# Two transposes of a software-pipelined attention stage change places, with the ScalarE copies and VectorE passes that follow them

## The chip, the cores and the metric

One Trainium2 chip, one of its cores. The metric is the device time of one execution in microseconds (us), as the median of several executions. TensorE is called PE here (its weight loads PEld), VectorE DVE, ScalarE ACT, GpSimd POOL and the DMA-issuing SyncE SP.

## The reference, cut to what matters

Thirty-two sequences of 256 tokens and width 256 pass through four gated residual steps:

```python
x = x + tanh(g_xattn[0]) * xattn0(layernorm(x), ctx, ctx)    # 16 heads, dot-product attention
x = x + tanh(g_ffn[0])   * ffn0(layernorm(x))                # ternary weights, low-rank side path, relu^2
x = x + tanh(g_xattn[1]) * align(ctx, layernorm(x))          # pairwise distances, DTW path, scatter-add
x = x + tanh(g_ffn[1])   * ffn1(layernorm(x))                # quantised activations, gelu

def ffn0(x):       # h = bitlinear(x, w_fc) + gate * (x @ v.T @ fast_b.T @ u.T)
    r = maximum(h, 0.0)
    return bitlinear(r * r, w_proj)

def distances(a, b):          # a: a context sequence, b: a normalised x sequence
    return sqrt(maximum(sum(a*a)[:, None] + sum(b*b)[None, :] - 2.0 * (a @ b.T), 0.0))
```

The change lies in the stage that makes the first two steps and the distances `a @ b.T` of the third.

## The kernel before

The program has three phases that follow each other: `attention_phase` (both steps of layer 0, and the distances of the alignment), `alignment_phase` (the dynamic program over the distance rows and its backtrack), and `last_layer_phase`. The change is in the first alone.

`attention_phase` works on one sequence (a "batch", two tiles of 128 tokens) at a time, in a software pipeline. One iteration `i` carries several batches at different depths: batch `i+2` (`a`) is turned and projected to queries and keys, batch `i+1` (`s`) gets its first scores and row maxima, batch `i` its second scores, exponentials and values, batch `i-1` (`z`) its output projection and the first layer of the feed-forward step, batch `i-2` (`y`) the second layer, the residual and the distance products. With 32 batches the iterations run from -4 to 33; `y` and `z` are both there in 31 of them, and `s` too in 30.

Each engine has its own list of work for an iteration, written out by hand, and goes through it strictly in order. The engines meet only at semaphores: a function that needs data or a free buffer begins with waits (`w(name, count)`). So an operation late on one engine holds back everything that stands behind it in the list of that engine.

What the change touches, for one iteration:

- PE, `turn_half(y)` (line 529): one transpose of `hpart` (the halves of the squared norms of `y`) into `B_LOW[:, 0]`. It waits for DVE's `y_low(y)`, which has then read the bank before (`yTl`, line 961).
- PE, `turn_xh2(z)` (line 357): four transposes of `xh2`, the normalised `x1` of batch `z`, which DVE's `ln2(z)` makes (line 942, `xh<-x`).
- PE, `products(y)` (lines 538 to 543): for each of two tiles six matmuls of context and turned `y`, and a seventh (`wb<-hrows,ones`, line 543) that adds the halves.
- PE, `low_rank(z)` (lines 550, 551): four matmuls on `x2h` and `x2l`, the two parts of the turned `xh2`. It waits for both.
- ACT, `half_copy(y)` (line 763, two small copies into `hrows`), `xh2_copy(z)` (line 753, `x2h`), `distance(y)` (line 792, `dd`, reads the products), `low_copy(z)` (line 757, `lowt`).
- DVE, `low_half(z)` (line 1007, `x2l`), `low_rank_half(z)` (line 1013, `lowt`), and `low_squares(z, k)` (line 1002, `r2l`), which waits for ACT's `square(z, k)` (line 778, `r2h`) and POOL's square (line 1147, `r`).
- PE, `fc(z, 0)` (lines 567 to 571), the first layer. Its bank is that of the products, so it waits for `distance(y)`.
- PE, `max_transpose(s)` (line 474), which waits for all sixteen row maxima of DVE (line 1033, `nmax`).

The waits of these functions that the profile's rows have to be read with:

```python
# PE
if t == 0: w("half_cp", b.n + 1)                      # products(y), before the first matmul of line 543
w("x2T_cp", b.n + 1), w("x2_low", b.n + 1)            # low_rank(z)
w("dist", b.n), w("vw_cp", b.n + 3)                   # fc(z, 0), with x2T_cp and x2_low
w("maxed", NH * (b.n + 1), NH * NB)                   # max_transpose(s)
w("maxed", NH * b.n + h - 1, NH * NB)                 # scores1(s), head h
# ACT
w("ab_mm", b.n + 1)                                   # distance(y)
w("low_mm", b.n + 1)                                  # low_copy(z)
```

Of the kernel before, what the change touches and what calls it, by code (L numbers as in the profile page):

```python
# [103 lines left out]
def attention_phase(nc, io, scr):  # L104
# [3 lines left out]
    with ExitStack() as ctx:  # L108
# [125 lines left out]
        def there(b):  # L234
            return not isinstance(b.n, int) or 0 <= b.n < NB
# [114 lines left out]
        def _(pe):  # L350
# [176 lines left out]
            def turn_half(b):  # L527
                w("halves", b.n + 1), w("x1_res", b.n + 2), w("y_low", b.n + 1), w("low_low", b.n + 1)
                pe.transpose(B_LOW[:, 0, 0:P], hpart[:].rearrange("p t r -> p (t r)"), ident[:])\
                    .then_inc(e["half_t"], 1)  # L530
# [43 lines left out]
            def iteration(i):  # L574
                s, a, z, y = i.off(1), i.off(2), i.off(-1), i.off(-2)
                if there(a):
                    turn_x(a)
                if there(s):
                    scores1(s, 0, 2)
                if there(a):  # L580
                    keys(a)
                if there(z):
                    turn_on(z)
                first = at(i, -1)
                if first:
                    turn_proj(0), turn_proj(1)
                if there(y):
                    proj(y, 0)
                if there(s):
                    scores1(s, 2, 4)  # L590
                if first:
                    turn_proj(2), turn_proj(3)
                if there(i):
                    scores2(i, 0, 2)
                if there(y):
                    proj(y, 1)
                if there(s):
                    scores1(s, 4, 6)
                if first:
                    spread_scale()  # L600
                if there(i):
                    scores2(i, 2, 4)
                if there(z):
                    out_proj(z)
                if there(i):
                    scores2(i, 4, 6)
                if there(a):
                    queries(a)
                if there(i):
                    scores2(i, 6, 8)  # L610
                if there(s):
                    values_proj(s)
                if there(y):
                    turn_y(y)
                if there(s):
                    scores1(s, 6, 8)
                if first:
                    turn_fc(0, W_B, 3), turn_low(0, W_C, 4)
                if there(i):
                    values(i, 0)  # L620
                    scores2(i, 8, 10)
                if there(y):
                    turn_half(y)
                if there(z):
                    turn_xh2(z)
                if there(y):
                    products(y)
                if there(z):
                    low_rank(z)
                if there(i):  # L630
                    scores2(i, 10, 12)
                if there(s):
                    scores1(s, 8, 10)
                if first:
                    turn_fc(1, W_B, 5), turn_low(1, W_C, 6)
                if there(i):
                    turn_o(i, 0)
                if there(z):
                    fc(z, 0)
                if there(i):  # L640
                    scores2(i, 12, 14)
                if there(s):
                    scores1(s, 10, 12)
                if first:
                    turn_fc(2, W_B, 7), turn_fc(3, W_C, 8)
                if there(z):
                    fc(z, 1)
                if there(i):
                    scores2(i, 14, 16)
                if there(s):  # L650
                    scores1(s, 12, 14)
                if there(z):
                    fc(z, 2)
                if there(s):
                    scores1(s, 14, 16)
                if there(i):
                    values(i, 1)
                if there(s):
                    max_transpose(s)
                if there(z):  # L660
                    fc(z, 3)
                if there(i):
                    turn_o(i, 1)
# [3 lines left out]
        def _(act):  # L667
# [74 lines left out]
            def copy_group(b, half):  # L742
                w("av_mm", 2 * b.n + half + 1, 2 * NB)
                w("o_t", 2 * (b.n - 1) + half + 1, 2 * NB)
                act.activation(osb[:, 2 * half:2 * half + 2, :], oacc[:], ACT.Copy).then_inc(e["o_cp"], 1)
# [5 lines left out]
            def xh2_copy(b):  # L751
                w("xh2_t", b.n + 1), w("fc_mm", 4 * b.n, 4 * NB)
                act.activation(x2h[:], B_XH2[:], ACT.Copy).then_inc(e["x2T_cp"], 1)
# [41 lines left out]
            def iteration(i):  # L795
                s, a, ct, z, y = i.off(1), i.off(2), i.off(3), i.off(-1), i.off(-2)
                if there(a):
                    xT_copy(a)
                if there(y):
                    square(y, 3)  # L800
                if there(a):
                    kh_copy(a)
                if there(z):
                    onT_copy(z)
                if there(a):
                    middle_part(a, "k_rem", kr, kp, "k_parts_mid")
                if there(z):
                    ctx_squares(z)
                if there(i):
                    exps(i, 0, 4)  # L810
                if there(z):
                    products_high(z)
                first = at(i, -1)
                if first:
                    put_proj(0), put_proj(1), put_proj(2), put_proj(3)
                if there(i):
                    exps(i, 4, 6)
                if there(a):
                    qh_copy(a)
                if there(i):  # L820
                    exps(i, 6, 8)
                if there(s):
                    values_copy(s)
                if there(y):
                    yT_copy(y)
                if there(a):
                    middle_part(a, "q_rem", qr, qp, "q_parts_mid")
                if there(i):
                    copy_group(i, 0)
                if there(y):  # L830
                    half_copy(y)
                if there(z):
                    xh2_copy(z)
                if there(i):
                    exps(i, 8, 10)
                if there(y):
                    distance(y)
                if there(z):
                    low_copy(z)
                if there(i):  # L840
                    exps(i, 10, 12)
                if there(ct):
                    ctx_high(ct)
                if there(z):
                    relu(z, 0)
                if there(i):
                    exps(i, 12, 14)
                if there(z):
                    square(z, 0)
                    relu(z, 1)  # L850
                if there(i):
                    exps(i, 14, 16)
                if there(z):
                    square(z, 1)
                    relu(z, 2)
                    square(z, 2)
                if there(i):
                    copy_group(i, 1)
                if there(z):
                    relu(z, 3)  # L860
                if first:
                    put_fc(wfcT[:, 0, 0:512], W_B, 7)
                    put_fc(low2[:, 0:512], W_C, 8)
                    put_fc(wfcT[:, 0, 512:1024], W_B, 9)
                    put_fc(low2[:, 512:1024], W_C, 10)
                    put_fc(wfcT[:, 1, 0:512], W_B, 11)
                    put_fc(wfcT[:, 1, 512:1024], W_C, 12)
# [3 lines left out]
        def _(v):  # L871
# [174 lines left out]
            def iteration(i):  # L1046
                s, a, nx, z, y = i.off(1), i.off(2), i.off(3), i.off(-1), i.off(-2)
# [36 lines left out]
                    v.tensor_scalar(ln_v[:, c], ln_mv[:, c, 1], EPS, None, ALU.add).then_inc(e["ln_var"], 1)  # L1084
                if there(a):
                    q_remainder(a)
                if there(z):
                    w("ln_rstd", norms(i, 2), 2 * NB + 5)
                    ln2(z)
                if there(y):  # L1090
                    y_low(y)
                if there(s):
                    maxima(s, 6, 8)
                if there(z):
# [12 lines left out]
                    low_squares(z, 0)  # L1107
                if there(s):
                    maxima(s, 12, 14)
                if there(s):  # L1110
                    maxima(s, 14, 16)
                if there(z):
                    low_squares(z, 1)
                if there(s):
                    split_max(s)
                if there(z):
                    low_squares(z, 2)
# [859 lines left out]
```

## Time and profile before

| what | value |
|---|---|
| three executions | 1766.41, 1769.40 and 1769.34 us, median 1769.34 |
| the profiled execution | 1766.41 us; its span, first to last instruction, is 1764.6 us |
| PE busy | 1340.7 us (76% of the span), 11430 matmuls |
| DVE busy | 1496.3 us (85%) |
| ACT busy | 1138.9 us (65%) |
| POOL busy | 639.5 us (36%) |
| mean granted PE clock | 0.876 of full speed |

The attention phase ends near 1064 us of the span, the alignment near 1400 us. The shares of the table are averages over these phases, which have different limits. A matmul's busy time is that of a pipelined instruction: two that follow each other overlap, so gaps on PE are read from the distance of the starts and not from the idle time.

### The profile page before, as it was taken

To read this page: it belongs to the slowest core of one execution; us is meant where nothing else is said; L and a number is where in the kernel's file an instruction comes from. 1 tells how busy PE (TensorE), PEld (TensorE's weight loads), DVE (VectorE), ACT (ScalarE), POOL (GpSimd) and SP (SyncE) were. 2 spreads that over 40 slices of the span, in tenths; PEclk is the share of its full clock that TensorE was granted. 3 is DMA by queue.
4 is the path that set the end of the run, shared out by engine and by line. 5 is a ranking of instruction groups with operands and counts; after the bars stand their busy time and mean duration, and the time that the engine had idled before them with its cause. 6 is when DMAs were issued, how large, how long until landed. Compare 5 with 4: busy or idle time off the path is not lost. (4 is left out here: it accounts for less than half of the span.)

```text
span 1764.6 us, 37315 instructions
## 1 busy us (share of the span) xinstructions
PE 1340.7 (76%) x11430; PEld 1068.1 (61%) x11461; DVE 1496.3 (85%) x4194; ACT 1138.9 (65%) x2399; POOL 639.5 (36%) x1094
## 2 busy tenths in 40 slices
PE   4799999999999999999999962323321005888996
PEld 3578888888888988888898752000000003666664
DVE  6778888888888888888888745999998998999995
ACT  3567777777777777777777642433334004999997
POOL 3333343434334343433433223000000004777885
PEclk8999999999999999999999996555555557999999
DMA  6454544545454454545444212222210003232221
GB/s 178 118 148 120 158 129 135 148 117 154 119 156 129 135 149 118 155 120 152 129 141 129 75 25 84 52 61 60 61 32 3 0 0 102 75 95 90 90 85 43
DMA packets 322941, 179.55 MB, mean 102 GB/s; under 512 B 93793, under 2 KB 318193, under 8 KB 322802
## 3 DMA queue, kind: packets, MB, share of 16 engines
q1 hardware_dynamic: 322802, 178.07, 36.1%
q8 instruction: 42, 0.69, 0.2%
q14 instruction: 97, 0.79, 0.2%
HBM read 122.91 MB, written 50.33 MB: 98 GB/s over the span
## 5 line engine op out<-in xcount | busy, mean ns | idle before, releaser
L1033 DVE TENSOR_REDUCE nmax<-s 128x2 f32<-128x512 f32 x512 | 328.2, 684 | 7.2 <-PE s L467 3.6
L740 ACT ACTIVATE pts<-s 128x512 f32<-128x512 f32 x512 | 278.6, 603 | 47.8 <-PE s L484 47.7
L1147 POOL TENSOR_TENSOR r<-rl 128x512 f32<-128x512 f32 x128 | 133.4, 1042 | 190.5 <-DVE r2l L1002 108.5
L467 PE MATMUL s<-kst,qst 96*128 96x256 bf16 x1024 | 163.6, 275 | 17.8 <-DMA qst<-q_parts_dram 9.8
L484 PE MATMUL s<-qst,kst 128*128 128x256 bf16 x1024 | 157.5, 275 | 5.9 <-ACT pts L740 5.0
L1425 PE MATMUL gate<-diag,one 128*128 128x512 f16 x35 | 21.3, 608 | 171.7 <-DVE left L1516 171.7
L567 PE MATMUL wb<-x2l,wfcT 128*128 128x256 f32 x512 | 143.6, 302 | 0.7 <-ACT dd L792 0.7
L770 ACT ACTIVATE rl<-wb,fscl 128x256 f32<-128x256 f32 x256 | 109.6, 492 | 46.1 <-PE wb L571 46.1
L568 PE MATMUL wb<-x2h,wfcT 128*128 128x256 f32 x512 | 132.7, 281 | 0.0
L433 PE MATMUL wb<-wprT,r2l 128*128 128x256 f32 x512 | 129.6, 292 | 2.8 <-DVE r2l L1002 2.8
L1541 DVE SCALAR_TENSOR_TENSOR hop<-iota,path,steps 32x256 f32<-32x256 f32 x255 | 120.7, 473 | 12.3 <-DMA steps<-step 3.4
L499 PE MATMUL oacc<-pts,vw 128*32 128x256 f32 x2048 | 123.8, 382 | 0.6 <-ACT pts L740 0.6
L434 PE MATMUL wb<-wprT,r2h 128*128 128x256 f32 x512 | 123.9, 281 | 0.0
L1425 PEld LDWEIGHTS gate<-diag,one 128*128 128x128 f16 x35 | 3.7, 105 | 189.0 <-DVE left L1516 175.4
L467 PEld LDWEIGHTS s<-kst,qst 96*128 96x128 bf16 x1024 | 88.5, 98 | 44.8 <-DVE nmax L1033 21.7
L1002 DVE TENSOR_TENSOR r2l<-r,r2h 128x512 fp32r<-128x512 f32 x128 | 88.0, 687 | 28.7 <-POOL r L1147 22.1
L1717 ACT ACTIVATE apart<-iota,mid 128x256 f32<-128x256 f32 x64 | 28.7, 508 | 124.3 <-DVEq L1923 118.9
L484 PEld LDWEIGHTS s<-qst,kst 128*128 128x128 bf16 x1024 | 83.6, 98 | 37.4 <-issue 13.4
L1361 ACT ACTIVATE rows_r<-rows_r 32x8 f32<-32x8 f32 x102 | 22.0, 216 | 123.0 <-DVE rows_r L1503 122.2
L1503 DVE TENSOR_TENSOR_SCAN rows_r<-best,rows_r,rows_d 128x64 f32<-128x64 f32 x280 | 99.4, 355 | 0.1
L433 PEld LDWEIGHTS wb<-wprT,r2l 128*128 128x128 f32 x512 | 97.3, 190 | 3.4 <-DVE r2l L1002 3.0
L567 PEld LDWEIGHTS wb<-x2l,wfcT 128*128 128x128 f32 x512 | 97.0, 189 | 2.1 <-issue 1.2
(304 smaller groups left out, 4548.4 us busy)
## 6 DMA issues: line engine op xcount, KB each, us to landing
kst<-k_parts_dram SPq DMA_DIRECT2D x384, 64.0 KB, 2.6
qst<-q_parts_dram SPq DMA_DIRECT2D x384, 64.0 KB, 2.4
k_parts_dram<-kp SPq DMA_DIRECT2D x32, 384.0 KB, 5.3
q_parts_dram<-qp SPq DMA_DIRECT2D x32, 384.0 KB, 3.1
xin<-in_x_dram SPq DMA_DIRECT2D x32, 256.0 KB, 3.1
cT_raw<-in_ctx_T_dram SPq DMA_DIRECT2D x32, 256.0 KB, 5.6
xres<-in_x_dram SPq DMA_DIRECT2D x32, 256.0 KB, 4.6
cin<-in_ctx_dram SPq DMA_DIRECT2D x32, 256.0 KB, 4.8
```

The source lines that it names most:

```text
L433: pe.matmul(B_PROJ[:, t, :], r2l[:, f, t * P:t * P + P], wprT[:, f, :], start=(f == 0), stop=False)
L434: last = pe.matmul(B_PROJ[:, t, :], r2h[:, f, t * P:t * P + P], wprT[:, f, :], start=False, stop=(f == FT - 1))
L467: last = pe.matmul(s1[h % 2][:, t, :], qst[b.p][0:MAXROW, h, t * P:t * P + P], kst[b.p][0:MAXROW, h, :], start=True, stop=True)
L484: last = pe.matmul(s2[h % 2][:, t, :], kst[b.p][:, h, t * P:t * P + P], qst[b.p][:, h, :], start=True, stop=True)
L499: last = pe.matmul(oacc[HW * j:HW * j + HW, g % 2, :], vw[b.p][:, t, HPG * g + j, :], pt[(HPG * g + j) % (2 * HPG)][:, t, :], start=(t == ...
L567: pe.matmul(B_FC[k][:, j, :], wfcT[:, c, f * P:f * P + P], x2l[:, c, :], start=(c == 0), stop=False)
L568: pe.matmul(B_FC[k][:, j, :], wfcT[:, c, f * P:f * P + P], x2h[:, c, :], start=False, stop=False)
L740: act.activation(pt[h % (2 * HPG)], s2[h % 2][:], ACT.Exp).then_inc(e["expd"], 1)
L770: last = act.activation(rl[:, k % 2, j, :], B_FC[k][:, j, :], ACT.Relu, scale=fscl[:, 2 * k + j:2 * k + j + 1])
L1033: v.tensor_reduce(nmax[:, T * h:T * h + T], s1[h % 2][:], AX.X, ALU.max, negate=True)\
L1147: pool.tensor_tensor(r2[:], rl[:, k % 2], rl[:, k % 2], ALU.mult)\
L1541: ch.link(v.scalar_tensor_tensor(hop[:], iota[:], path[:, i + 1:i + 2], steps[:, i, :], ALU.is_le, ALU.mult, accum_out=path[:, i:i + 1]))
```

## The change

On PE, `turn_xh2(z)` now stands before `turn_half(y)`. On ACT, `xh2_copy(z)` stands before `half_copy(y)`, and `low_copy(z)` before `distance(y)`. On DVE, `y_low(y)` stands before the wait for the reciprocal root and `ln2(z)`, and `low_squares(z, 1)` before `maxima(s, 14, 16)`. No instruction is added, removed or altered, and no buffer or semaphore.

```diff
@@ PE, iteration @@
                     scores2(i, 8, 10)
+                if there(z):
+                    turn_xh2(z)
                 if there(y):
                     turn_half(y)
-                if there(z):
-                    turn_xh2(z)
-                if there(y):
                     products(y)
                 if there(z):
                     low_rank(z)
@@ ACT, iteration @@
                     copy_group(i, 0)
+                if there(z):
+                    xh2_copy(z)
                 if there(y):
                     half_copy(y)
-                if there(z):
-                    xh2_copy(z)
                 if there(i):
                     exps(i, 8, 10)
+                if there(z):
+                    low_copy(z)
                 if there(y):
                     distance(y)
-                if there(z):
-                    low_copy(z)
                 if there(i):
                     exps(i, 10, 12)
@@ DVE, iteration @@
                     q_remainder(a)
+                if there(y):
+                    y_low(y)
                 if there(z):
                     w("ln_rstd", norms(i, 2), 2 * NB + 5)
                     ln2(z)
-                if there(y):
-                    y_low(y)
                 if there(s):
                     maxima(s, 6, 8)
@@ DVE, further down @@
                 if there(s):
                     maxima(s, 12, 14)
+                if there(z):
+                    low_squares(z, 1)
                 if there(s):
                     maxima(s, 14, 16)
-                if there(z):
-                    low_squares(z, 1)
-                if there(s):
                     split_max(s)
```

## Rows read from the trace of the kernel before

**Rows 1.** Busy time by stretch: stretch, length, PE, PEld, DVE, ACT, POOL, PEclk, DMA share, GB/s.

```profile
174.20:913.90 739.70, 738.56 (x7011) 644.31 (x7010) 626.99 (x1368) 562.12 (x1225) 291.19 (x408) 1.00 0.48 137
500.00:530.73 30.73, 30.71 (x295) 26.81 (x294) 26.11 (x59) 23.41 (x51) 12.12 (x18) 1.00 0.47 138
975.00:1064.00 89.00, 69.23 (x604) 58.16 (x603) 50.60 (x107) 51.87 (x116) 24.98 (x43) 0.96 0.18 49
```

**Rows 2.** PE in order of time, one iteration: start, length, line, tiles, count.

```profile
529.90 0.61 PE L484 MATMUL s<-qst,kst 128*128 128x256 bf16 x4
530.44 0.30 PE L529 MATMUL wb<-ident,hpart 128*128 128x128 f32 x1
530.58 0.61 PE L357 MATMUL wb<-ident,xh 128*128 128x128 f32 x4
530.95 0.37 PE L538 MATMUL wb<-yTl,cDh 128*128 128x256 f32 x1
...
531.73 0.28 PE L543 MATMUL wb<-hrows,ones 128*128 128x256 bf16 x1
...
532.56 0.28 PE L543 MATMUL wb<-hrows,ones 128*128 128x256 bf16 x1
532.83 0.36 PE L550 MATMUL wb<-x2h,low 128*128 128x256 f32 x1
...
533.27 0.28 PE L551 MATMUL wb<-x2l,low 128*128 128x256 f32 x1
533.39 0.61 PE L484 MATMUL s<-qst,kst 128*128 128x256 bf16 x4
533.84 0.60 PE L467 MATMUL s<-kst,qst 96*128 96x256 bf16 x4
...
534.64 0.36 PE L567 MATMUL wb<-x2l,wfcT 128*128 128x256 f32 x1
...
542.66 0.28 PE L474 MATMUL wb<-ident,nmax 128*32 128x128 f32 x1
```

**Rows 3.** PE in order of time, the last iteration of the phase.

```profile
1053.41 0.28 PE L543 MATMUL wb<-hrows,ones 128*128 128x256 bf16 x1
1053.45 0.36 PE L550 MATMUL wb<-x2h,low 128*128 128x256 f32 x1
```

**Rows 4.** DVE in order of time, the iteration of rows 2.

```profile
528.85 0.74 DVE L942 TENSOR_SCALAR xh<-x,ln_mv,ln_y 128x256 f32<-128x256 f32 x2 [0.19 <-POOL ln_y L1163]
529.50 0.69 DVE L961 TENSOR_TENSOR yTl<-wb,yTh 128x512 fp32r<-128x512 f32 x1
...
532.04 0.69 DVE L1007 TENSOR_TENSOR x2l<-wb,x2h 128x512 fp32r<-128x512 f32 x1 [0.66 <-issue]
...
539.13 1.28 DVE L1033 TENSOR_REDUCE nmax<-s 128x2 f32<-128x512 f32 x2
```

**Rows 5.** ACT in order of time, the same iteration.

```profile
530.78 0.55 ACT L763 ACTIVATE hrows<-wb 32x128 bf16<-32x128 f32 x2 [0.15 <-PE wb L529]
531.35 0.60 ACT L753 ACTIVATE x2h<-wb 128x512 fp32r<-128x512 f32 x1
531.85 1.08 ACT L740 ACTIVATE pts<-s 128x512 f32<-128x512 f32 x2
532.88 0.84 ACT L792 ACTIVATE dd<-wb,aa 128x256 f32<-128x256 f32 x2
533.62 0.38 ACT L757 ACTIVATE lowt<-wb 128x256 fp32r<-128x256 f32 x1
533.88 1.10 ACT L740 ACTIVATE pts<-s 128x512 f32<-128x512 f32 x2
...
536.10 0.84 ACT L770 ACTIVATE rl<-wb,fscl 128x256 f32<-128x256 f32 x2 [0.60 <-PE wb L571]
...
539.97 0.68 ACT L778 ACTIVATE r2h<-rl 128x512 fp32r<-128x512 f32 x1
```

**Rows 6.** PE's weight loads, the same iteration.

```profile
540.47 0.11 PEld L467 LDWEIGHTS s<-kst,qst 96*128 96x128 bf16 x2 [0.30 <-DVE nmax L1033]
```

More of the change, by code:

```diff
@@ L621, in iteration @@
                     scores2(i, 8, 10)
-                if there(y):
-                    turn_half(y)
                 if there(z):
@@ L626, in iteration @@
                 if there(y):
+                    turn_half(y)
                     products(y)
@@ L1109, in iteration @@
                     maxima(s, 12, 14)
-                if there(s):
-                    maxima(s, 14, 16)
                 if there(z):
@@ L1114, in iteration @@
                 if there(s):
+                    maxima(s, 14, 16)
                     split_max(s)
```

## The prediction

> **What bounds the kernel now.** I read the busy time by stretch first [rows 1]. In the steady part of the attention phase PE has a matmul in flight for 738.56 of 739.70 us, at the full clock, while DVE is busy for 626.99. In the single iteration of 30.73 us PE shows 30.71. So this phase is a row of matmuls nearly without a hole, and here only what opens or closes a hole on PE changes the time. The change is nothing but an order of work in this phase; the phases behind it are left as they are.
>
> A busy share so near to one hides holes, since pipelined matmuls overlap. The second view is therefore PE in order of time, read by the distance of the starts [rows 2], and held against a place where the same neighbours follow each other unhindered. That shows three holes in an iteration:
>
> - Ahead of `turn_half`: a block of four score matmuls takes 0.45 us from its start to that of the next group (533.39 to 533.84), but 0.54 where `turn_half` follows (529.90 to 530.44). Hole: 0.09. Its releaser is `yTl`, which ends at 529.50 + 0.69 = 530.19 [rows 4]; the transpose starts 0.25 after that.
> - Ahead of `low_rank`: 0.27 from the seventh product matmul (532.56) to it (532.83), against 0.04 for the same pair in the last iteration [rows 3]. Hole: 0.23. Its releaser is `x2l`, ending at 532.04 + 0.69 = 532.73, 0.10 before [rows 4].
> - Inside `scores1(s, 14, 16)`: a weight load held for 0.30 by `nmax` [rows 6], of which about 0.1 is the ordinary distance. Hole: about 0.19.
>
> The third view is ACT in order of time [rows 5]: what it does between `hrows` and the first `rl`, since four of the moved items stand there.
>
> **The change, step by step.** I carry the iteration of rows 2 forward from its last undisturbed matmul block, at 529.90.
>
> (a) `y_low` ahead of `ln2`. The wait of 0.19 for `ln_y` [rows 4] is now filled by `yTl`, which ends about 0.9 earlier. `ln2` then starts at about 529.17 and ends near 529.91. `turn_xh2` can start at 529.90 + 0.45 = 530.35, which leaves 0.4 even for a slow wait of 0.25. So the hole of 0.09 closes. DVE itself is about 0.3 ahead afterwards, but next waits for `x2h` anyway.
>
> (b) The two transposes and their copies. The four transposes start at 530.35, and a group of them lasts 0.61 (rows 2), of which the first old start distance was 0.01 long, so I take their end at 530.95. ACT started `hrows` 0.04 after the end of its transpose (530.44 + 0.30 to 530.78), so `x2h` runs from 530.99 and its successor may start 0.50 later (531.35 to 531.85): `half_copy` at 531.49, and with its 0.55 it ends at 532.04 [rows 5]. Before, it ended at 531.33. PE meanwhile: `turn_half` at 530.79, the products from 530.82, and 0.78 later (530.95 to 531.73) the matmul on `hrows`, at 531.60. It finds its data missing. The shortest release of PE by another engine is 0.06: `nmax` ends at 539.13 + 1.28 = 540.41 and PE loads at 540.47 [rows 4, 6]. So it goes at 532.10. New hole: 0.50. Behind it in PE's list stands everything, so nothing fills it. Before, the data was there 0.40 ahead of that matmul; that cover is used up.
>
> (c) `low_copy` ahead of `distance`. The second product group ends with its seventh matmul 0.83 later (531.73 to 532.56), at 532.93. `x2l` was released by `x2h`, now ending at 531.59 instead of 531.95; it ends near 532.37, so the hole of 0.23 closes and `low_rank` starts 0.04 on, at 532.97. Its last matmul ends 0.72 after its start (532.83 to 533.27 + 0.28), now 533.69. ACT has finished the exponentials by 533.1 and stands waiting until 533.73, although the products for `distance` are complete since 533.2. `low_copy` takes 0.26 to the next start (533.62 to 533.88), then `distance` its 0.84: it ends at 534.83, where it used to end at 532.88 + 0.84 = 533.72. `fc(z, 0)` writes the bank that `distance` reads. PE's natural arrival is 532.97 + 0.56 + 1.25 (532.83 to 533.39 and 533.39 to 534.64) = 534.78. With the release of 0.25 as for `turn_half`, which like `fc(z, 0)` has four waits before its first load, it starts at 535.08. New hole: 0.30, and between 0.11 (release 0.06) and 0.50 (a release of 0.45, were each of the loop's waits evaluated anew). PE is now 0.44 behind the old iteration. ACT's following exponentials are 0.84 late, but 0.60 of idle ahead of the first `rl` [rows 5] and the 0.44 by which `rl` itself is later take that in.
>
> The Trainium skill, "Perfetto Trace Analysis", section "Identifying Dependency Chains", says that an instruction which waits for several engines may have separate semaphore instructions put ahead of it. The two releases of this trace, 0.06 at a single wait and 0.25 at four, agree with that; taken at its word for `fc(z, 0)` it gives the same 0.30.
>
> (d) `low_squares(z, 1)` ahead of `maxima(s, 14, 16)`. It waits for `r2h` of `square(z, 1)`, which ended at 539.97 + 0.68 = 540.65 [rows 5] and follows the first layer, so at 541.09 now. DVE is done with `maxima(s, 12, 14)` by then and stands idle; before, it went on to the last two maxima. It releases 0.09 later (531.95 to 532.04, rows 4 and 5), works 0.61 on `r2l`, then 1.28 on the maxima: 541.18 + 0.61 + 1.28 = 543.07. `max_transpose` naturally arrives at 542.66 + 0.44 = 543.10. With a release of 0.06 the hole is 0.03; with 0.25 it is 0.22. It has three waits, and in the loop their counts are worked out from a register, so I take 0.22, and 0.47 as the far end. What the earlier `r2l` frees (`r` of POOL) is used only much later in the iteration, behind `rl` of `fc(z, 3)`, which PE sets: worth nothing.
>
> Sum for an iteration: -0.09 - 0.23 + 0.50 + 0.30 + 0.22 = +0.70 us. The third old hole stays, since its chain (`rl`, `r2h`, `r2l`, maxima) moves with PE. With 30 iterations in which all three batches are there: +21 us. On the profiled execution that is 1766.4 + 21 = 1787.4; the median of the three runs lies 2.9 above the profiled one, which would make 1790.3. I name 1789.
>
> **The rivals.** *Both orders swapped, nothing lost:* the change closes the holes of 0.09 and 0.23 and opens none. That needs `half_copy` to end 0.50 earlier than worked out, at 531.54, so the transposes and both copies of ACT would have to overlap more than any neighbouring pair in rows 5. Price: -0.32 x 30 = -10 us, 1757 to 1760. Against it stands the order of two in-order lists; for it, only that DVE is ahead. *Only the `hrows` hole counts:* the releases at `fc(z, 0)` and `max_transpose` turn out hidden. -0.32 + 0.50 = +0.18, 5.4 us, 1772 to 1775. For it: both margins in (c) and (d) are differences of a few tenths between long chains. *The change does nothing:* possible if another engine paced the phase, so that PE's holes float. DVE, the next one, has 112 us to spare in 739.70 [rows 1], so I see no such engine; 1766 to 1770. *The long releases:* with 0.50 in (c) and 0.47 in (d) the sum is +1.15, 34 us, 1801 to 1804. *The clock falls:* more and larger holes on PE could cost it its full clock of 2.4 GHz. In the run-out of the phase, 69.23 of 89 us busy, the granted clock is still 0.96 [rows 1], so holes of half a microsecond should not. Were a tenth of each iteration run at 1.2 GHz, it would cost 3 us each, 90 in all, 1856. The Trainium skill, "TensorE: Matmul & The Clock Gate", section "A second HAM failure mode: psum-queue depth-cycling", describes exactly such a loss from frequent short idles; this trace, with three short holes an iteration at a clock of 1.00, does not show it.
>
> **How the numbers follow.** The forecast with its own bounds (release times from 0.06 to 0.45) gets 0.78; only the `hrows` hole 0.08; nothing 0.03; the gain 0.05; the long releases 0.05; the clock 0.01. The lower bounds of (b), (c) and (d) give -0.32 + 0.50 + 0.11 + 0.03 = +0.32, 9.6 us, 1776 to 1779. The range runs from 1778 to 1799, which leaves out the far end of the long releases and the mild cases. Within 0.2% (3.5 us, about what a measurement of this kernel can tell from no change): 0.04. Faster: 0.05. Slower: 0.91.
>
> **What the changed profile would show.** (a) `turn_xh2` 0.45 after the start of the score block ahead of it, no hole there. (b) Before the first matmul on `hrows` a hole of about 0.5, with ACT's second `hrows` ending 0.06 before. (c) ACT idle about 0.6 ahead of `lowt`, the first matmul of `fc(z, 0)` 0.25 after the end of `dd`, `low_rank` 0.04 behind its neighbour. (d) DVE idle about 0.4 ahead of the second `r2l` of the iteration and PE late at `max_transpose`. An iteration of about 31.4 us instead of 30.73. Wrong would be: `hrows` ending before 531.6 in this iteration's terms, a DVE or ACT that paces the phase, or a release so unlike 0.06 and 0.25 that (c) and (d) vanish or double.

## The result, and the profile after

| | before | changed |
|---|---|---|
| median | 1769.37 us (1766.41 to 1770.3, 4 runs) | 1801.06 us (1799.01 to 1803.57, 4 runs) |
| ratio | | 1.0182, 95% interval 1.0163 to 1.0203 |
| profiled execution, span | 1764.6 us | 1800.1 us |

The change makes the kernel 31.7 us slower. Slower was forecast, with 1789 us; the measured time lies outside the range of 1778 to 1799. By the working of the prediction an iteration should have grown by 0.70 us; it grew by 1.17. Thirty times 1.17 is 35 us, and the two profiled executions are 35.5 us apart. The medians are 31.7 apart, since the profiled execution of before is the fastest of its four.

The busy time by stretch of the changed kernel (columns as in [rows 1]). The first stretch goes from the transposes that open an iteration to those that open the 23rd after it; the first stretch of [rows 1] spans 24 iterations in the same way.

```profile
178.09:913.87 735.78, 715.62 (x6718) 616.47 (x6717) 617.99 (x1311) 539.15 (x1174) 278.75 (x391) 1.00 0.46 132
593.90:625.85 31.95, 31.11 (x294) 26.82 (x293) 26.87 (x57) 23.43 (x52) 12.12 (x17) 1.00 0.46 132
```

735.78 / 23 = 31.99 us an iteration, against 739.70 / 24 = 30.82. The clock is 1.00 in both. PE, in whose busy time holes hardly showed before, now lacks 0.84 us in this one iteration. DVE is *busier*. In the long stretches, where an iteration has 57 passes in both kernels (1311 / 23 and 1368 / 24), they take 26.87 us an iteration (617.99 / 23) against 26.12 (626.99 / 24): some pass that does the same work has become longer. That is the first trace of what the prediction missed.

PE of the changed kernel in order of time; its lines answer to [rows 2].

```profile
610.13 0.61 PE L484 MATMUL s<-qst,kst 128*128 128x256 bf16 x4
611.02 0.66 PE L357 MATMUL wb<-ident,xh 128*128 128x128 f32 x4 [0.28 <-DVE xh L941]
611.51 0.27 PE L529 MATMUL wb<-ident,hpart 128*128 128x128 f32 x1
611.54 0.36 PE L538 MATMUL wb<-yTl,cDh 128*128 128x256 f32 x1
...
612.22 0.28 PE L540 MATMUL wb<-yTh,cDh 128*128 128x256 f32 x1
612.79 0.28 PE L543 MATMUL wb<-hrows,ones 128*128 128x256 bf16 x1 [0.30 <-ACT hrows L762]
...
613.63 0.28 PE L543 MATMUL wb<-hrows,ones 128*128 128x256 bf16 x1
613.67 0.36 PE L550 MATMUL wb<-x2h,low 128*128 128x256 f32 x1
...
614.22 0.61 PE L484 MATMUL s<-qst,kst 128*128 128x256 bf16 x4
...
615.78 0.35 PE L567 MATMUL wb<-x2l,wfcT 128*128 128x256 f32 x1
...
624.02 0.27 PE L474 MATMUL wb<-ident,nmax 128*32 128x128 f32 x1 [0.17 <-issue]
624.13 0.38 PE L567 MATMUL wb<-x2l,wfcT 128*128 128x256 f32 x1
```

Read by the distance of the starts:

- From the score block to the `xh` transposes 0.89 us, where 0.45 is undisturbed: a hole of 0.44, released by `xh` of DVE. The four transposes themselves take 0.49 to the next start, where 0.44 is undisturbed (565.87 to 566.31 in `only_b`, below): 0.05 more. This hole was not forecast.
- `hrows`: 1.25 from the first product (611.54 to 612.79), against 0.78 in [rows 2]: a hole of 0.47. Forecast 0.50.
- `low_rank` follows 0.04 behind its neighbour, as forecast: the old hole of 0.23 is closed.
- First layer: 1.56 from the scores (614.22 to 615.78) against 1.25: a hole of 0.31. Forecast 0.30.
- `max_transpose`: 8.24 from the first layer (615.78 to 624.02) against 8.02: 0.22. Forecast 0.22. The matmul behind it follows after 0.11, where the trace of before has 0.04 (542.66 to 542.70): 0.07 more.

Together 0.44 + 0.05 + 0.47 + 0.31 + 0.22 + 0.07 - 0.23, and -0.09 for the closed hole ahead of `turn_half`: +1.24 us. The iteration shown grew by 1.22 (30.73 to 31.95).

DVE and POOL around the new hole, changed kernel, in order of time; the DVE lines answer to the first two of [rows 4].

```profile
608.80 0.68 DVE L960 TENSOR_TENSOR yTl<-wb,yTh 128x512 fp32r<-128x512 f32 x1
609.40 1.57 DVE L941 TENSOR_SCALAR xh<-x,ln_mv,ln_y 128x256 f32<-128x256 f32 x2
610.89 1.28 DVE L1032 TENSOR_REDUCE nmax<-s 128x2 f32<-128x512 f32 x2
```

```profile
609.62 1.19 POOL L1129 TENSOR_TENSOR qp<-qr,qp 128x512 bf16<-128x512 f32 x1 [0.58 <-ACT qp L720]
```

The two `xh` passes of `ln2` take 1.57 us; in [rows 4] they take 0.74. Between the first and the second, POOL has started `qp<-qr,qp`, and the pair ends 0.16 after POOL's pass (609.62 + 1.19 = 610.81 to 609.40 + 1.57 = 610.97). The view of the tile `xh`, from 200 to 900 us, shows it for all iterations (nanoseconds, least/median/most):

```profile
L942 DVE TENSOR_SCALAR xh<-x,ln_mv,ln_y x46: 406/412/417, 220.4 to 898.6; 128x256 f32<-128x256 f32 x46
```

is the kernel before, and

```profile
L941 DVE TENSOR_SCALAR xh<-x,ln_mv,ln_y x44: 404/827/1255, 225.5 to 897.7; 128x256 f32<-128x256 f32 x44
```

the changed one: one pass of each pair unchanged, the other three times as long. Before, POOL started the same `qp` while DVE was already in the second `xh` pass or past it:

```profile
529.40 1.21 POOL L1131 TENSOR_TENSOR qp<-qr,qp 128x512 bf16<-128x512 f32 x1 [0.58 <-ACT qp L721]
```

(`xh` starts at 528.85 in [rows 4], its second pass 0.32 later.) The `yTl` pass then ran beside `qp`, reading PSUM, in an unchanged 0.69. The change put the pass that is held where one that is not had been.

The kernel before has the same hold in another place. In the last three iterations that have a `z`, where POOL has no `qp` to make and goes on to `cDl` at once, the `xh` pair takes 1.69, 1.68 and 1.67 us:

```profile
1018.78 1.68 DVE L942 TENSOR_SCALAR xh<-x,ln_mv,ln_y 128x256 f32<-128x256 f32 x2 [0.83 <-POOL ln_y L1163]
```

```profile
1018.71 1.27 POOL L1141 TENSOR_TENSOR cDl<-cD_raw,cDh 128x512 fp32r<-128x512 f32 x1
```

Here POOL starts 0.07 before the first pass of the pair, and it is the first that is held: it lasts 1.36 us. So the hold could be read from the trace of before, and it is not tied to `qp`.

ACT of the changed kernel, answering to [rows 5]:

```profile
611.72 0.60 ACT L752 ACTIVATE x2h<-wb 128x512 fp32r<-128x512 f32 x1 [0.85 <-PE wb L357]
612.21 0.53 ACT L762 ACTIVATE hrows<-wb 32x128 bf16<-32x128 f32 x2
612.76 1.09 ACT L739 ACTIVATE pts<-s 128x512 f32<-128x512 f32 x2
614.41 0.39 ACT L756 ACTIVATE lowt<-wb 128x256 fp32r<-128x256 f32 x1 [0.56 <-PE wb L551]
614.70 0.83 ACT L791 ACTIVATE dd<-wb,aa 128x256 f32<-128x256 f32 x2
```

`hrows` ends at 612.74 and PE goes on at 612.79; `dd` ends at 615.53 and PE goes on at 615.78. These are the two releases, 0.05 and 0.25, that the prediction had taken from other places as 0.06 and 0.25.

### The profile page after: what moved, and what is told of

It is laid out like the page before. It is cut to its first block and busy times, and to the rows that moved or that the text cites. A ratio compares the mean times of both kernels' runs of the same rounds, so it can differ in the third digit from the quotient of the medians.

```text
span 1800.1 us, 37315 instructions
## 1 busy us (share of the span) xinstructions
PE 1355.3 (75%) x11430; PEld 1070.5 (59%) x11461; DVE 1517.7 (84%) x4194; ACT 1139.7 (63%) x2399; POOL 638.9 (35%) x1094
```

## The experiments

Each was run beside the kernel before on the same chip. Two theories had to be told apart first. *Collision:* DVE's second `xh` pass waits for POOL's `qp`. *Order:* `turn_xh2` comes late because it is now first in PE's list, or `ln2` because of its new place behind `y_low`, whatever POOL does.

**Part (a) undone** (`without_a`):

```diff
 # DVE, changed kernel
-                if there(y):
-                    y_low(y)
                 if there(z):
                     w("ln_rstd", norms(i, 2), 2 * NB + 5)
                     ln2(z)
+                if there(y):
+                    y_low(y)
```

> The changed kernel with one part undone: on DVE ln2 stands ahead of y_low again, the rest stays changed. Theory (the two engines collide): in the changed kernel the second of the two xh passes of ln2 lasts 1.25 us instead of 0.41, because it now starts at the same time as POOL's qp<-qr,qp and waits for it; that keeps turn_xh2 about 0.44 us too long on PE in most iterations. Undone, both passes take 0.41, there is no hole ahead of turn_xh2, and the holes ahead of hrows (0.46), of the first layer (0.31) and of max_transpose (0.3) remain: about 15 us less than the changed kernel, 1785 to 1791. Rival (turn_xh2 is late because it is now the first in PE's list and waits for a longer chain of semaphores, whatever DVE does): the hole stays, 1799 to 1803.

Measured: 1785.92 us (1781.82 to 1787.74), before 1768.3, ratio 1.0096 (1.008 to 1.0112). The passes are back at 0.41:

```profile
L941 DVE TENSOR_SCALAR xh<-x,ln_mv,ln_y x44: 405/411/417, 223.2 to 884.9; 128x256 f32<-128x256 f32 x44
```

So parts (b), (c) and (d) cost 17.6 us together, and (a) the rest. The transposes that open an iteration stand at 144.96 and, 25 iterations on, at 932.05: 31.48 us an iteration, 0.67 more than before (143.50 to 913.85, 30.81). The expectation names as rival only what PE's list does; the other half of the order theory, that `ln2` is long or late by its place behind `y_low`, is not excluded by this run.

**All orders kept, POOL made to wait** (`pool_waits`):

```diff
 # POOL, changed kernel
+                if there(z):
+                    w("ln2", z.n + 1)
                 if there(a):
                     parts(a, "q_parts", qr, qp)
```

> The changed kernel, all of its orders kept, with one wait more on POOL: parts(a, q_parts), which is qp<-qr,qp, waits for ln2(z). So the two never run at the same time, while DVE's order stays that of the change. Theory (collision): the xh passes take 0.41 each, the hole ahead of turn_xh2 is gone, 1785 to 1791, as without_a. Rival (the place of ln2 behind y_low, or the wait for the reciprocal root between them, makes the pass long or late): xh stays near 1.57 for the pair and the time at 1799 to 1803, or more since POOL is later.

Measured: 1787.31 us (1784.29 to 1788.05), ratio 1.0106 (1.0091 to 1.0121). DVE and then POOL, in order of time:

```profile
601.01 0.68 DVE L960 TENSOR_TENSOR yTl<-wb,yTh 128x512 fp32r<-128x512 f32 x1
601.61 0.73 DVE L941 TENSOR_SCALAR xh<-x,ln_mv,ln_y 128x256 f32<-128x256 f32 x2
```

```profile
602.41 1.16 POOL L1129 TENSOR_TENSOR qp<-qr,qp 128x512 bf16<-128x512 f32 x1 [1.16 <-DVE xh L941]
```

PE, same stretch:

```profile
602.35 0.61 PE L484 MATMUL s<-qst,kst 128*128 128x256 bf16 x4
602.80 0.27 PE L357 MATMUL wb<-ident,xh 128*128 128x128 f32 x1
```

With every order of the change in place, an added wait makes the kernel 14 us faster than the changed one. DVE's order is that of the change, its pair of passes takes 0.73 us again, and PE turns `xh` 0.45 behind the scores, without a hole. An iteration takes 31.48 us (145.34 to 932.23 for 25), as in `without_a`. Order alone is ruled out; the collision is shown.

**Part (a) alone** (`only_a`), the kernel before with `y_low` ahead of `ln2`:

```diff
 # DVE, kernel before
                 if there(a):
                     q_remainder(a)
+                if there(y):
+                    y_low(y)
                 if there(z):
                     w("ln_rstd", norms(i, 2), 2 * NB + 5)
                     ln2(z)
-                if there(y):
-                    y_low(y)
```

> The kernel before with part (a) alone: y_low ahead of ln2 on DVE. Theory (collision): the hole of 0.12 ahead of turn_half closes, the second xh pass is held by POOL, turn_xh2 waits about 0.3 us behind turn_half; part of that is taken in by the hole of 0.23 that stood ahead of low_rank anyway, so 0.1 us an iteration more than before, 1771 to 1775. Rival (no collision without the swapped transposes): only the 0.12 is won, 1765 to 1767.

Measured: 1774.54 us (1770.3 to 1777.33), ratio 1.0034 (1.0021 to 1.0048). The collision needs nothing but this edit. DVE, then PE:

```profile
596.74 1.57 DVE L942 TENSOR_SCALAR xh<-x,ln_mv,ln_y 128x256 f32<-128x256 f32 x2
```

```profile
597.92 0.27 PE L529 MATMUL wb<-ident,hpart 128*128 128x128 f32 x1
598.36 0.65 PE L357 MATMUL wb<-ident,xh 128*128 128x128 f32 x4 [0.18 <-DVE xh L942]
...
600.39 0.28 PE L543 MATMUL wb<-hrows,ones 128*128 128x256 bf16 x1
600.54 0.36 PE L550 MATMUL wb<-x2h,low 128*128 128x256 f32 x1
```

The `xh` transposes wait 0.44 instead of 0.14 behind `turn_half`, but `low_rank` waits only 0.15 instead of 0.27: part of the delay goes into a hole that was there already. From the scores to `low_rank` it is 3.07 us (597.47 to 600.54) against 2.93 in [rows 2]. In the full change that hole is closed by (b), so (a) costs more there (15.1 us by medians, 1801.06 to 1785.92) than alone (6.2).

**Part (b) alone** (`only_b`):

```diff
 # PE, kernel before
+                if there(z):
+                    turn_xh2(z)
                 if there(y):
                     turn_half(y)
-                if there(z):
-                    turn_xh2(z)
 # ACT, kernel before
+                if there(z):
+                    xh2_copy(z)
                 if there(y):
                     half_copy(y)
-                if there(z):
-                    xh2_copy(z)
```

> The kernel before with part (b) alone: turn_xh2 ahead of turn_half on PE and xh2_copy ahead of half_copy on ACT. Theory: no collision, since ln2 is early; the holes of 0.12 and 0.23 close, one of 0.46 opens ahead of the first matmul on hrows; with a little of the lowt chain behind it 0.1 to 0.2 us an iteration, 1772 to 1776. Rival (swapping the transposes by itself costs the hole ahead of turn_xh2): 0.5 us an iteration more, 1786 to 1790.

Measured: 1775.9 us (1775.21 to 1777.43), ratio 1.0048 (1.0035 to 1.0061), 7.6 us. PE:

```profile
565.87 0.60 PE L357 MATMUL wb<-ident,xh 128*128 128x128 f32 x4
566.31 0.27 PE L529 MATMUL wb<-ident,hpart 128*128 128x128 f32 x1
566.34 0.37 PE L538 MATMUL wb<-yTl,cDh 128*128 128x256 f32 x1
...
567.59 0.28 PE L543 MATMUL wb<-hrows,ones 128*128 128x256 bf16 x1 [0.31 <-ACT hrows L762]
...
568.40 0.28 PE L543 MATMUL wb<-hrows,ones 128*128 128x256 bf16 x1
568.44 0.37 PE L550 MATMUL wb<-x2h,low 128*128 128x256 f32 x1
```

The transposes of `xh` stand 0.45 behind the scores (565.42), and `low_rank` 0.04 behind its neighbour: two holes closed. The matmul on `hrows` comes 1.25 behind the first product instead of 0.78: one opened, of 0.47. The swapped transposes alone do not make the 0.5 us an iteration of the rival.

**Part (c) alone** (`only_c`):

```diff
 # ACT, kernel before
+                if there(z):
+                    low_copy(z)
                 if there(y):
                     distance(y)
-                if there(z):
-                    low_copy(z)
```

> The kernel before with part (c) alone: low_copy ahead of distance on ACT. Theory (a release of PE through four waits takes 0.25 us after the end of dd): low_copy waits for low_rank, dd ends about 1 us later, fc(z, 0) starts about 0.3 us late, 30 times: 1775 to 1780. Rival (part (c) costs only behind the other holes): no change, 1766 to 1770.

Measured: 1778.51 us (1774.41 to 1779.38), ratio 1.0062 (1.0049 to 1.0076). PE:

```profile
598.85 0.61 PE L484 MATMUL s<-qst,kst 128*128 128x256 bf16 x4
...
600.41 0.36 PE L567 MATMUL wb<-x2l,wfcT 128*128 128x256 f32 x1
```

1.56 us between them, as in the changed kernel, against 1.25 in [rows 2].

**Part (d) alone** (`only_d`):

```diff
 # DVE, kernel before
+                if there(z):
+                    low_squares(z, 1)
                 if there(s):
                     maxima(s, 14, 16)
-                if there(z):
-                    low_squares(z, 1)
                 if there(s):
                     split_max(s)
```

> The kernel before with part (d) alone: low_squares(z, 1) ahead of maxima(s, 14, 16) on DVE. Theory: the last two maxima wait for r2h, max_transpose is 0.3 us late on PE, 1774 to 1779. Rival (the earlier r2l lets POOL and then PE go on sooner, which pays for it): 1764 to 1770.

Measured: 1774.36 us (1771.58 to 1777.56), ratio 1.0039 (1.0025 to 1.0053), 6.6 us. PE:

```profile
606.56 1.93 PE L499 MATMUL oacc<-pts,vw 128*32 128x256 f32 x32
608.69 0.27 PE L474 MATMUL wb<-ident,nmax 128*32 128x128 f32 x1 [0.20 <-issue]
```

`max_transpose` comes 2.13 behind the block ahead of it, against 1.87 before (540.79 to 542.66). The earlier `r2l` bought nothing that PE could use.

**A move that closes a hole** (`only_squares`):

```diff
 # DVE, kernel before
                 if there(s):
                     maxima(s, 10, 12)
-                if there(z):
-                    low_squares(z, 0)
-                if there(s):
                     maxima(s, 12, 14)
+                if there(z):
+                    low_squares(z, 0)
```

> The kernel before with another move: low_squares(z, 0) behind maxima(s, 12, 14) on DVE instead of ahead of it. It waits for r2h of the first square, and the two maxima behind it release scores1(s, 14, 16): the hole of 0.18 us within those scores. Theory (holes on PE are what sets this phase): the hole closes, 0.18 us an iteration, 5 us in all, 1762 to 1765. Rival (a new wait takes its place, POOL's second square being 1.4 us later and with it r2l): 1767 to 1772.

Measured: 1762.9 us (1760.08 to 1766.19), before 1767.76, ratio 0.9972 (0.996 to 0.9984), 4.9 us faster. PE, at `scores1(s, 14, 16)`:

```profile
631.63 0.61 PE L467 MATMUL s<-kst,qst 96*128 96x256 bf16 x4
632.17 1.93 PE L499 MATMUL oacc<-pts,vw 128*32 128x256 f32 x32
```

The four score matmuls take 0.54 to the next start, against 0.73 before (540.06 to 540.79): the hole of 0.19 is closed. This is the mirror of (d): a pass that waits for ACT and POOL goes *behind* the maxima that PE waits for.

**Both, and part (a) made safe** (`a_waits_squares`): the diffs of `only_a`, `pool_waits` and `only_squares` together, on the kernel before.

> The kernel before with part (a), with POOL's qp<-qr,qp waiting for ln2, and with low_squares(z, 0) behind maxima(s, 12, 14). Theory: y_low first closes the hole of 0.12 ahead of turn_half, the wait on POOL keeps the xh passes at 0.41 each, the move of the squares closes 0.18: 9 us less than before, 1758 to 1762. Rival (POOL's later work or the later squares come back as a wait): 1765 to 1771.

Measured: 1753.92 us (1751.68 to 1755.26), ratio 0.9921 (0.9908 to 0.9935), faster than both kernels. PE in order of time:

```profile
616.37 0.61 PE L484 MATMUL s<-qst,kst 128*128 128x256 bf16 x4
616.82 0.27 PE L529 MATMUL wb<-ident,hpart 128*128 128x128 f32 x1
616.93 0.60 PE L357 MATMUL wb<-ident,xh 128*128 128x128 f32 x4
...
618.90 0.28 PE L543 MATMUL wb<-hrows,ones 128*128 128x256 bf16 x1
619.18 0.36 PE L550 MATMUL wb<-x2h,low 128*128 128x256 f32 x1
```

`turn_half` stands 0.45 behind the scores, without a hole; the hole ahead of `low_rank` is still there (0.28). Expected were 9 us, measured are 13.8. The opening transposes of the last batch (`turn_x`) come 9.4 us earlier in the profiled executions (944.62 to 935.18). The rest lies in the iterations behind it, where the kernel before has the hold on `cDl` shown above. There POOL's added wait keeps `cDl` back too (DVE, then POOL):

```profile
1008.93 0.74 DVE L942 TENSOR_SCALAR xh<-x,ln_mv,ln_y 128x256 f32<-128x256 f32 x2
```

```profile
1009.75 1.28 POOL L1140 TENSOR_TENSOR cDl<-cD_raw,cDh 128x512 fp32r<-128x512 f32 x1 [0.85 <-DVE xh L942]
```

and `yTl` no longer stands behind a long `ln2`. In the kernel before PE stood idle for `yTl` for 1.56 us ahead of the `turn_half` at 1021.31 and for 3.96 ahead of the next, at 1049.71; here it is nothing (1009.74) and 1.61 (1036.19). From `turn_half` to `turn_half` these two steps take 27.64 and 26.45 us instead of 29.56 and 28.40: 3.9 us. How they divide between DVE's order and POOL's wait was not tried.

| kernel | median us | ratio to before (95%) |
|---|---|---|
| changed, (a) to (d) | 1801.06 | 1.0182 (1.0163 to 1.0203) |
| changed without (a) | 1785.92 | 1.0096 (1.008 to 1.0112) |
| changed, POOL waits for `ln2` | 1787.31 | 1.0106 (1.0091 to 1.0121) |
| (a) alone | 1774.54 | 1.0034 (1.0021 to 1.0048) |
| (b) alone | 1775.90 | 1.0048 (1.0035 to 1.0061) |
| (c) alone | 1778.51 | 1.0062 (1.0049 to 1.0076) |
| (d) alone | 1774.36 | 1.0039 (1.0025 to 1.0053) |
| squares behind the maxima | 1762.90 | 0.9972 (0.9960 to 0.9984) |
| (a), POOL waits, squares behind | 1753.92 | 0.9921 (0.9908 to 0.9935) |

The four parts alone cost 6.2, 7.6, 10.8 and 6.6 us, 31.2 in sum, next to the 31.7 of the whole; that they add up is chance, since (b), (c) and (d) alone make 25.0 and together 17.6, and (a) costs 6.2 alone and 15.1 on top of them.

## Why the prediction was wrong, point by point

**What bounds the phase: right.** PE's holes set the time. The six runs in which the holes grew on balance were slower than before, the two in which they shrank were faster, down to the 0.18 us of `only_squares`.

**(a): here it failed.** The step reads "`ln2` then starts at about 529.17 and ends near 529.91", and it counts a margin of 0.4 us ahead of `turn_xh2`. It carried the pass's duration of [rows 4] to a new place in time without looking at what POOL does there. The start was right (in the changed kernel `xh` starts 0.60 behind `yTl`, as taken); the duration was not, 1.57 instead of 0.74. The margin of 0.4 turned into a hole of 0.44, and 0.05 within the transposes. Also "DVE itself is about 0.3 ahead afterwards" was wrong for the same reason. The row that would have told it, POOL's `qp` at 529.40, was in the trace and not among the rows of the prediction: by the prediction's own numbers `ln2` would run from 529.17 to 529.91, right across its start, and its second pass would start at 529.49, 0.09 after `qp`, which is the distance measured in the changed kernel. The clue for the price stood in the same trace: in the run-out the `xh` pass held beside `cDl` ends 0.16 after it (1018.78 + 1.36 to 1018.71 + 1.27). By that `ln2` ends near 529.40 + 1.21 + 0.16 = 530.77, 0.4 behind the 530.35 at which PE arrives. None of the rivals named this mechanism.

The Trainium skill, "SBUF — State Buffer", section "Summary: rules for kernel authors", says that a DVE operation in a 2-port mode, or with two SBUF inputs while the GpSimd operation reads SBUF, and a GpSimd operation exclude each other, and that the second to issue waits until the first has finished. The traces agree in part: the DVE pass that starts second ends after POOL's, and with the overlap taken away it lasts 0.41 again. But it ends only 0.16 us after POOL's recorded end, where a pass that had waited for that end would need its 0.41. And POOL's `qp` in the kernel before, which starts 0.23 into the second `xh` pass, is only 0.05 longer than with no overlap at all (1.21 against 1.16 in `pool_waits`). Which of the two conditions applies to `xh`, no run here shows.

**(b): right.** Hole ahead of `hrows` 0.47 (0.50 forecast), the old hole ahead of `low_rank` closed.

**(c): right.** 0.31 (0.30), with the release of 0.25 confirmed. That a release grows with the number of waits, as the working has it, does not hold in general: `turn_xh2` has three waits in the code (`ln2`, `qh_cp`, `q_rem`) and goes 0.05 after the end of `xh` in the changed kernel (610.97 to 611.02), `low_rank` has five and goes 0.10 after `x2l` in [rows 2] and [rows 4]. So it was in part luck that `fc(z, 0)` is released like `turn_half`; why some releases take 0.25 stays open.

**(d): right in mechanism,** 0.22 as forecast, with a further 0.07 behind it that was not. The far end of 0.47 belongs to a release of 0.50; with the 0.45 named in (c) it is 0.42, and the sum of "the long releases" 1.10 instead of 1.15.

**Sum.** Without (a)'s collision an iteration is longer than before by 0.67 us in `without_a` and 0.66 in `pool_waits`, where the working gave 0.70, and the kernel 17.6 and 19.0 us slower, where it gave 21. The missing term is worth 15.1 us by the one and 13.8 by the other, and it alone carries the time out of the range. The rivals: the gain, the mild case and the no-change case did not happen; the clock stayed at 1.00 in the steady stretch; "the long releases", whose sum comes near the measured time, is the wrong reason for it, since the releases were of the forecast length.

## What to carry to other kernels

When a pass is moved in time, look at every engine in the stretch where it lands, not only at the engines whose semaphores it shares: here a DVE pass of 0.41 us became one of 1.25 because a POOL pass with no data in common had started 0.1 us earlier. Where the bounding engine has its work in one strict list, a producer's pass that waits for a third engine belongs behind the passes that the bounding engine needs next; that order was worth 5 us one way (`only_squares`) and cost 6.6 the other (`only_d`). Where the old trace shows a pass of one length in most iterations and of another in a few, as `xh` in the run-out here, what stands beside it in the few is worth a look before anything is moved. And an added wait can pay: holding POOL, which has time to spare, gave back 14 us.

## What the runs showed of the hardware that was not expected

- A DVE `TENSOR_SCALAR` pass from SBUF to SBUF, 128x256 f32, lasts 0.41 us free and 1.25 us when it starts 0.09 after a POOL pass of 1.19 us. Two DVE passes that read PSUM are not held: `yTl` beside the same POOL pass lasts 0.69, and the pair of `nmax` beside `cDl` 1.28, as ever.
- POOL itself loses little: `qp` lasts 1.19 us in the collision, 1.21 in the kernel before, where it starts within the second `xh` pass, and 1.16 with no `xh` pass beside it (`pool_waits`).
- The same 0.84 us of added pass cost 15.1 us of the kernel in one surrounding and 6.2 in another, as an older hole behind it was closed or open.
